# The last four tiles of a routed feed-forward stage cut from 256 rows to 128

### Which function is being tuned?

```python
logits = jnp.einsum('bsh,eh->bse', x, Wr)
top_v, top_i = jax.lax.top_k(jax.nn.softmax(logits, axis=-1), 2)
top_v = top_v / jnp.sum(top_v, axis=-1, keepdims=True)
out = jnp.zeros_like(x)
for e in range(8):
    w_e = jnp.sum(jnp.where(top_i == e, top_v, 0.0), axis=-1)
    h = jax.nn.gelu(jnp.einsum('bsh,mh->bsm', x, W1[e]) + b1[e], approximate=False)   # m: 1024
    out = out + (jnp.einsum('bsm,hm->bsh', h, W2[e]) + b2[e]) * w_e[..., None]
```

### What does the change do?

The tiles are counted in halves: 19 tiles of 256 rows, and 4 of 128 rows behind them. An expert whose number of 128-row halves is odd has its last half in one of the four single tiles, as long as there are any. The single tiles load the same 2 MB of weights; their transposes, up products, gelus, splits of hidden values, down products, results and output adds cover 128 rows. The table is made in two passes (`spread`), the second behind the weight split of the first tile.

```diff
+SINGLES = 4
+HALF_TILES = (TOKENS * CHOICES + EXPERTS2 * (P - 1)) // P
+PAIRS = max((HALF_TILES - odd) // 2 + max(0, odd - SINGLES) for odd in range(EXPERTS2 + 1))
+TILES = PAIRS + SINGLES        # 19 + 4
...
# ScalarE
-                        act.activation(bank[u][:, h * TILE:(h + 1) * TILE], bank[u][:, h * TILE:(h + 1) * TILE], ACT.Gelu,
+                        act.activation(bank[u][:, h * TILE:h * TILE + n * P], bank[u][:, h * TILE:h * TILE + n * P], ACT.Gelu,
...
# VectorE
+            link(dve.tensor_scalar(r_half, r_end, -float(P), None, ALU.add))
+            link(dve.tensor_tensor(r_cmp, r_half..., con[:, C_TILE_ROWS:C_TILE_ROWS + 8]..., ALU.is_gt))
+            link(dve.tensor_reduce(r_full, r_cmp, AX_X, ALU.add))
+            link(dve.tensor_tensor(r_odd, r_tiles, r_full, ALU.subtract))
+            link(dve.tensor_tensor_scan(r_alone, ones_w[:, 0:E8], r_odd, 0.0, ALU.mult, ALU.add))
+            link(dve.scalar_tensor_tensor(r_alone, r_alone, float(SINGLES), r_odd, ALU.is_le, ALU.mult))
+            link(dve.tensor_tensor(r_tiles, r_tiles, r_alone, ALU.subtract))
+            def spread(count, first, n, base):
...
# the 14 instructions that made the table before, for the tiles first to first + n
...
+            spread(r_tiles, 0, PAIRS, con[:, C_PLACE:C_PLACE + E8])
             for q in range(QUARTERS):
                 split_lo(W_MO, 0, q)
+            link(dve.scalar_tensor_tensor(r_full, r_full, float(TILE), con[:, C_PLACE:C_PLACE + E8], ALU.mult, ALU.add))
+            spread(r_alone, PAIRS, SINGLES, r_full)
...
# GpSimd
-                for u in range(SUBS):
+                for u in range(n):
                     pool.indirect_dma_start(out=out, ...)
...
# TensorE
-                        last = product(bank[u][:, halves(h)], w, (xt_hi[:, slot, c, :], xt_lo[:, slot, c, :]), c == 0, c == DC - 1)
+                        last = product(bank[u][:, h * TILE:h * TILE + n * P], w,
+                                       (xt_hi[:, slot, c, 0:n * P], xt_lo[:, slot, c, 0:n * P]), c == 0, c == DC - 1)
...
-                    for s in range(SUBS):
+                    for s in range(n):
                         last = product(bank[4 + slot][:, s * D:(s + 1) * D], (h_hi[:, u, at], h_lo[:, u, at]), w, ...)
```

More of the change, by code:

```diff
@@ L45 @@
 TILE = 256
-TILES = (TOKENS * CHOICES + EXPERTS2 * (TILE - 1)) // TILE
+SINGLES = 4
+HALF_TILES = (TOKENS * CHOICES + EXPERTS2 * (P - 1)) // P
+PAIRS = max((HALF_TILES - odd) // 2 + max(0, odd - SINGLES) for odd in range(EXPERTS2 + 1))
+TILES = PAIRS + SINGLES
 SUBS = TILE // P
@@ L50 @@
 SLOTS = EXPERTS2 * TOKENS + TILE
+assert PAIRS == 19 and TILES <= 24
 ROW = D + 2
@@ L63, with subs_of, subs_through @@
 ROUTED = CHOICES * SUBS
+def subs_of(t):
+    return SUBS if t < PAIRS else 1
+def subs_through(t):
+    return sum(subs_of(i) for i in range(t % 2, t + 1, 2))
 CV = 8
@@ L95, in program @@
         spare = sb("spare", [P, P], BF16)
-        small = sb("small", [P, 530])
+        small = sb("small", [P, 562])
         te_sb = sb("te_sb", [P, 2 * TE], I32)
@@ L230, in program, with both @@
         b2w = take(2 * SUBS, D).rearrange("p (s u) d -> p s u d", u=SUBS)
+        def both(a, n):
+            return a.rearrange("p (c n) -> p c n", c=2)[:, :, 0:n * P]
         xt_hi, xt_lo = (a[:, :, 0:2 * TILE].rearrange("p c (s n) -> p s c n", s=2) for a in (act_hi, act_lo))
@@ L253, in program @@
         r_tiles, r_end, r_begin, r_te, r_base, r_cmp = take(E8), take(E8), take(E8), take(TE), take(TE), take(E8, 8)
+        r_half, r_full, r_odd, r_alone = (take(E8) for _ in range(4))
         take = pieces(big, 2 * n_reg)
@@ L267, in load_profile, with load_tokens @@
             queue.dma_start(cond_raw[:, b, :], cond_w[bass.ds(prof, 1), :, :].rearrange("a p n -> p (a n)")).then_inc(cond_in[b // 2], 16)
-        def load_tokens(queue, t, at):
+        def load_tokens(queue, t, at, n=SUBS):
             row = queue.value_load(te_sb[0:1, bass.ds(t + TE, 1)], min_val=0, max_val=SLOTS - TILE)
-            queue.dma_start(xt[:, at, :, :], routed_x[bass.ds(row, TILE), :].rearrange("(u p) r -> p u r", p=P))\
+            queue.dma_start(xt[:, at, 0:n, :], routed_x[bass.ds(row, n * P), :].rearrange("(u p) r -> p u r", p=P))\
                  .then_inc(xt_in[at], 16)
@@ L316, in _, with load_tile @@
                     load_weights(w_ex[bass.ds(kind + k, 1), :, :].rearrange("a p n -> p (a n)"), W_EX + 2 * b + k)
-            def load_tile(t, at, t_before):
+            def load_tile(t, at, t_before, n=SUBS):
                 e = sp.value_load(te_sb[0:1, bass.ds(t, 1)], min_val=0, max_val=EXPERTS2 - 1)
@@ L331, in load_tile @@
                 if at > 1 or t_before is not None:
-                    load_tokens(sp, t, at)
+                    load_tokens(sp, t, at, n)
                 quarter(2)
@@ L348, in _ @@
                 load_tile(t, t % XT, t // 2 - 1)
-            with sp.Fori(1, (TILES - PEELED) // XT) as i:
+            with sp.Fori(1, (TILES - PEELED) // XT - 1) as i:
                 for j in range(XT):
                     load_tile(XT * i + PEELED + j, (PEELED + j) % XT, 2 * i + (PEELED + j) // 2 - 1)
-            sp.wait_ge(added[0], 16 * SUBS * (TILES - TILES // 2))
-            sp.wait_ge(added[1], 16 * SUBS * (TILES // 2))
+            sp.wait_ge(experts_done, 2)
+            sp.wait_ge(tiles_done, 2)
+            for t in range(PAIRS, TILES):
+                load_tile(t, t % XT, t // 2 - 1, 1)
+            sp.wait_ge(added[0], 16 * subs_through(TILES - 1))
+            sp.wait_ge(added[1], 16 * subs_through(TILES - 2))
         @block.scalar
@@ L568, in _, with tokens_hi, routed_step @@
                 split_hi(W_MO, 0, q)
-            def tokens_hi(t, slot):
+            def tokens_hi(t, slot, n=SUBS):
                 act.wait_ge(tokens_ready, t + 1)
-                act.activation(xt_hi[:, slot, :, :], bank[6].rearrange("p (c n) -> p c n", c=DC), ACT.Copy).then_inc(tokens_hi_done, 1)
-            def routed_step(t, slot, at, n_in, last):
+                act.activation(xt_hi[:, slot, :, 0:n * P], both(bank[6], n), ACT.Copy).then_inc(tokens_hi_done, 1)
+            def routed_step(t, slot, at, n_in, last, n=SUBS):
                 act.wait_ge(b_in[at], 32 * n_in)
@@ L578, in routed_step @@
                     if u == 1 and not last:
-                        tokens_hi(t + 1, 1 - slot)
+                        tokens_hi(t + 1, 1 - slot, n)
                     act.wait_ge(moe_ready, t * UNITS + u + 1)
                     for h in range(2):
-                        act.activation(bank[u][:, h * TILE:(h + 1) * TILE], bank[u][:, h * TILE:(h + 1) * TILE], ACT.Gelu,
+                        act.activation(bank[u][:, h * TILE:h * TILE + n * P], bank[u][:, h * TILE:h * TILE + n * P], ACT.Gelu,
                                        bias=b1r[:, at, 2 * u + h:2 * u + h + 1]).then_inc(moe_gelu, 1)
                     act.wait_ge(moe_gelu, 2 * (t * UNITS + u) + 2)
-                    act.activation(h_hi[:, u, :], bank[u][:, :], ACT.Copy).then_inc(moe_hi, 1)
+                    act.activation(both(h_hi[:, u, :], n), both(bank[u], n), ACT.Copy).then_inc(moe_hi, 1)
                     if not last:
@@ L596, in _ @@
             for t in range(TILES - XT, TILES):
-                routed_step(t, t % 2, t % XT, t // XT + 1, t == TILES - 1)
+                routed_step(t, t % 2, t % XT, t // XT + 1, t == TILES - 1, 1)
         @block.vector
@@ L960, in _ @@
             link(dve.tensor_reduce(r_tiles, r_cmp, AX_X, ALU.add))
[L961 to L977, removed]
+            link(dve.tensor_scalar(r_half, r_end, -float(P), None, ALU.add))
+            link(dve.tensor_tensor(r_cmp, r_half.unsqueeze(2).to_broadcast([P, E8, 8]),
+                                   con[:, C_TILE_ROWS:C_TILE_ROWS + 8].unsqueeze(1).to_broadcast([P, E8, 8]), ALU.is_gt))
@@ new lines, in _ @@
+            link(dve.tensor_reduce(r_full, r_cmp, AX_X, ALU.add))
[4 more added lines that the diff above has]
+            def spread(count, first, n, base):
+                link(dve.tensor_tensor_scan(r_end, ones_w[:, 0:E8], count, 0.0, ALU.mult, ALU.add))
+                link(dve.tensor_tensor(r_begin, r_end, count, ALU.subtract))
+                past, own, rows_at = (a[:, first:first + n, :] for a in (r_past, r_own, r_from))
+                iota_t = con[:, C_IOTA:C_IOTA + n].unsqueeze(2).to_broadcast([P, n, E8])
+                dve.tensor_tensor(past, r_end.unsqueeze(1).to_broadcast([P, n, E8]), iota_t, ALU.is_le)
+                link(dve.tensor_tensor(own, r_begin.unsqueeze(1).to_broadcast([P, n, E8]), iota_t, ALU.is_le))
+                link(dve.tensor_reduce(r_te[:, first:first + n], past, AX_X, ALU.add))
+                link(dve.tensor_scalar(r_te[:, first:first + n], r_te[:, first:first + n], float(E8 - 1), None, ALU.min))
+                dve.tensor_copy(te_sb[:, first:first + n], r_te[:, first:first + n]).then_inc(experts_done, 1)
+                dve.tensor_tensor(own, own, past, ALU.subtract)
```

(82 more changed lines are left out.)

### Where does the old version spend its time?

How to read it: one execution, slowest core, us unless ns; L and a number is a source line. 1 busy time by engine, 2 the same in 40 slices (tenths; PEclk the granted TensorE clock), 3 DMA queues, 4 the chain that set the end, 5 groups by cost and what they waited for, 6 DMA issues and landing times.

```text
span 964.4 us, 16076 instructions
## 1 busy us (share of the span) xinstructions
PE 913.5 (95%) x6037; PEld 829.5 (86%) x6037; DVE 534.6 (55%) x929; ACT 490.0 (51%) x797; POOL 234.5 (24%) x135
## 2 busy tenths in 40 slices
PE   6999998999999999999999999982999999999995
PEld 3778776888888888889999999981899999999995
DVE  4754446322232234225467667655677777777772
ACT  4533234322242223225455555532788888888882
POOL 2010003030010000001112333323144444444443
PEclk9799999899999999999999999995899999999998
DMA  7210003979223002004455655404788888888873
GB/s 252 63 54 1 1 1 125 267 177 268 63 88 130 0 1 88 0 0 137 151 165 182 197 176 183 135 34 158 230 231 234 235 229 233 232 230 230 232 177 33
DMA packets 55552, 135.60 MB, mean 141 GB/s; under 512 B 8680, under 2 KB 25832, under 8 KB 55502
## 3 DMA queue, kind: packets, MB, share of 16 engines
q1 hardware_dynamic: 43150, 107.48, 36.6%
q0 software_dynamic: 12352, 27.43, 12.8%
HBM read 105.10 MB, written 29.79 MB: 140 GB/s over the span
## 4 chain that ended last, share of the span: by engine, by line
PE 90%; DVE 4%; DMA 2%; ACT 2%; issue 1%; POOL 0%; POOLq 0%; SPq 0%; DVEq 0%; ACTq 0%
PE bank L1145 28%; PE bank L1147 27%; PE bank L1146 27%; PE bank L1509 1%; PE bank L1446 1%; PE bank L1184 1%; DMA routed_x<-rows,small 1%; PE bank L1274 1%; PE bank L1355 1%; DMA big<-routed_x 1%; PE bank L1192 1%; PE bank L1212 1%; PE bank L1427 1%; DVE big L862 0%; DMA big<-in_xT 0%
## 5 line engine op out<-in xcount | busy, mean ns | idle before, releaser
L1145 PE MATMUL bank<-act_hi,w_hi 128*128 128x256 f32 (+2 forms) x912 | 293.6, 322 | 3.2 <-DVE act_lo L983 1.4
L1147 PE MATMUL bank<-act_hi,w_lo 128*128 128x256 f32 (+2 forms) x912 | 287.2, 315 | 0.0
L1146 PE MATMUL bank<-act_lo,w_hi 128*128 128x256 f32 (+2 forms) x912 | 287.1, 315 | 0.0
L624 DVE SCALAR_TENSOR_TENSOR h_lo<-bank,h_hi 128x512 fp32r<-128x512 f32 x192 | 132.3, 691 | 275.5 <-ACT h_hi L368 275.4
L368 ACT ACTIVATE h_hi<-bank 128x512 fp32r<-128x512 f32 x192 | 114.5, 598 | 328.4 <-PE bank L1147 267.4
L1145 PEld LDWEIGHTS bank<-act_hi,w_hi 128*128 128x128 f32 x912 | 175.3, 192 | 15.9 <-DVE act_lo L983 1.8
L1146 PEld LDWEIGHTS bank<-act_lo,w_hi 128*128 128x128 f32 x912 | 175.6, 193 | 10.1
L1147 PEld LDWEIGHTS bank<-act_hi,w_lo 128*128 128x128 f32 x912 | 175.2, 192 | 10.5
L1145 PE MATMUL bank<-h_hi,w_hi 128*128 128x512 f32 (+1 forms) x512 | 179.3, 350 | 2.7 <-DVE h_lo L624 2.7
L1146 PE MATMUL bank<-h_lo,w_hi 128*128 128x512 f32 (+1 forms) x512 | 172.9, 338 | 0.0
L1147 PE MATMUL bank<-h_hi,w_lo 128*128 128x512 f32 (+1 forms) x512 | 172.8, 337 | 0.0
(11 more groups left out here) (161 smaller groups left out, 946.9 us busy)
## 6 DMA issues: line engine op xcount, KB each, us to landing
raw<-in_w_moe SPq DMA_DIRECT2D x92, 512.0 KB, 4.8
raw<-in_w_ex SPq DMA_DIRECT2D x64, 512.0 KB, 4.0
routed_x<-rows POOLq DMA_DIRECT2D x2, 8385.0 KB, 43.3
raw<-in_w_sh SPq DMA_DIRECT2D x12, 512.0 KB, 4.1
big<-routed_x SPq DMA_DIRECT2D x23, 258.0 KB, 3.9
big<-in_moe_b SPq DMA_DIRECT2D x23, 128.0 KB, 5.4
big<-in_cond_w SPq DMA_DIRECT2D x8, 260.0 KB, 4.0
big<-in_xT SPq DMA_DIRECT2D x4, 512.0 KB, 5.0
```

What stands on the lines that cost most here:

```text
L624: dve.scalar_tensor_tensor(h_lo[:, u % RING, :], bank[u % RING][:, :], 0.0, h_hi[:, u % RING, :].bitcast(F32), ALU.max, ALU.subtract).then ...
L1145: pe.matmul(out, a_hi, b_hi, start=start, stop=False, skip_group_check=True)
L1146: pe.matmul(out, a_hi, b_lo, start=False, stop=False, skip_group_check=True)
L1147: return pe.matmul(out, a_lo, b_hi, start=False, stop=stop, skip_group_check=True)
```

### What were the times without the change?

| | |
|---|---|
| median of 3 runs | 967.88 us (966.87 to 968.12) |
| profiled execution, own time | 966.21 us |
| its span in the trace | 964.4 us |
| PE busy | 913.5 us (95%) |
| weight load (PEld) busy | 829.5 us (86%) |
| VectorE busy | 534.6 us (55%) |
| ScalarE busy | 490.0 us (51%) |
| mean granted TensorE clock | 0.971 |

### What was predicted before the run?

TensorE was taken to bound the tile stage at 12.00 us a tile; 11.4 us saved in the four tiles and 1.9 at the end, less 2.3 at the start, net 11.0, gave 957.0 us, range 953.5 to 961.5.

### What happened to the run time?

Slower: a run takes 0.59% more time than it did.

| | before | after |
|---|---|---|
| median | 967.22 us (965.83 to 968.12, 5 runs) | 972.57 us (972.25 to 973.7, 5 runs) |
| ratio | | 1.0059, 95% interval 1.0044 to 1.0073 |
| profiled execution, own time | 966.21 us | 972.43 us |
| its span | 964.4 us | 970.6 us |
| PE busy | 913.5 us | 915.8 us, with 102 matmuls fewer |

What follows compares the result with a forecast made beforehand.

Steps and rivals of the forecast that it cites:

- A single tile needs 8.4 us of TensorE: Each single tile: 48 up matmuls at 0.112 us, 24 down at 0.117, about 0.2 for transposes; 8.4 us.
- Two of the four tiles are bound by transfers, 9.3 us each: Last four tiles: 2.1 of 2.8 MB are weights, so transfers shrink only to about 9.2 us, binding two tiles.
- About 1 us of exposed waits: Last four tiles: 1 us of waits added to 8.5 + 9.3 + 9.3 + 8.5, making 36.6 us.
- The clock might fall to half, 15 us a tile, 979 us in all: Rival: shorter units leave TensorE waiting, clock halves, 0.21 us a matmul; four tiles 60 instead of 48 us; chance slower 0.07.
- The first tile starts 2.3 us later: Stage start: extra chained VectorE instructions cost 4.2 us; with 1.92 us of slack, the first tile starts 2.3 us later.
- 1.9 us gained at the end: Kernel end: one output add of two goes, 1.6 us and an issue gap, 1.9 us saved.

### Why was the prediction wrong?

The main cause of the measured outcome: with tiles of 8.5 us in place of 12 us, the load of the last tile's rows came 3.0 us late, TensorE stood idle, its granted clock fell from 1.00 to 0.50, and the 128-row work behind it ran at half clock up to its last two matmuls. That cost 3.0 us of waiting and 13.5 us of clock. With nothing changed but a buffer of its own for those rows, the kernel took 957.19 us instead of 972.57; with the wait kept and extra matmuls put into it, 958.93 us.

Point by point:

- *A single tile needs 8.4 us of TensorE, because up products of 128 columns start 0.11 us apart and only the down product halves.* Right: with the late rows cured, the transposes of two successive single tiles start 8.5 us apart (920.05 and 928.57 us) at the full clock. The four tiles, from the first product of the first to the last matmul, then took 37.7 us, where they had taken 50.1 in the kernel before: 12.4 us gained, where 11.4 had been forecast.
- *Two of the four tiles are bound by transfers, 9.3 us each.* Too dear: 1.6 us for this and 1 us of waits were forecast; with the late rows cured both together cost about 1.6 us (37.7 - 4 x 8.5, less 2.1 us of work left over from the tile before), 0.83 us of it one wait for rows.
- *About 1 us of exposed waits.* This step failed: the changed kernel's TensorE waited 0.65 and 2.99 us for rows, 3.6 us, and the second wait brought 13.5 us of half clock, for which the sum had no term. The sum took each transfer's size and share, but not the chain that a transfer hangs on: a tile's rows go into the buffer of the tile four before it, which is free only when that tile's output adds have landed. The add took 7.29 us to land and the load behind it 3.67 us. From VectorE's results of that tile to the last tile's transposes the whole chain took 15.9 us (915.53 to 931.45); with tiles of 256 rows there had been 17.4 us for it (912.68 to 930.07), with the short ones TensorE was ready after 12.9 us (928.46).
- *The clock might fall to half, 15 us a tile, 979 us in all; chance with the slower side 0.07.* This was the mechanism that came, and it was given too little weight. The even 12.00 of 12.00 us busy said that TensorE does not wait at 12 us a tile, not how much room there was. The price was right at 0.21 us a matmul (though 12 us on 967.9 make 980 rather than 979); it held for the last tile and most of the one before instead of all four.
- *The first tile starts 2.3 us later, through both passes of the table.* Size nearly right (2.7 us by the traces), the place only in part: moved behind the first tokens' low part, the second pass cost nothing and TensorE's idle time there was 1.41 us as before the change, so the first pass had fitted into the slack.
- *1.9 us gained at the end, with one output add of two gone.* 1.5 us, from the last matmul to the end of the span.

So the forecast of 957.0 us is nearly the time of the kernel without the late load, 957.19 us. That nearness is in part luck: the gain in the tiles was 1.0 us larger than forecast, while the start and the end came out 0.4 us worse each. What it lacked was the chain of that load, and what a short idle time costs with such tiles behind it.

The Trainium skill, "TensorE: Matmul & The Clock Gate", section "HAM oscillation — how this bites in real kernels", tells of thin matmuls whose waits for DMA let the clock drop, so that each next piece starts slow. The trace agrees: the drop falls into the 3.0 us wait for rows (0.82 over that stretch, 0.50 behind it). The Trainium skill, on the same page in the section "What's actually happening", lets the clock follow how busy TensorE has lately been. Here the trace differs, and the measurement decides: TensorE was printed as busy for 8.00 of 8.00 us at a clock of 0.50, and the clock did not come back until the last two matmuls, 29.5 us behind the wait.

### What carries over to other kernels?

When a change makes a step of a pipeline shorter, list for each load what frees its buffer, add up that chain from the rows (here an output add of 7.3 us and a load of 3.7 us), and set it against the new time of a step rather than the old one. Then price an idle time of TensorE together with the clock behind it: look in the trace for how soon the clock came back after an earlier stall, and whether the work that would follow this one is of the same form. A short last tile can reuse space that its own shortness leaves free, which here took the wait away at no cost.

### What did the runs show of the hardware?

- A single tile's work held the full clock but did not regain it. With the late load gone it ran at 1.00 from the first single tile to the end, 37.7 us; after a fall it stayed at 0.50 for 29.5 us, and rose only under the last two of 18 matmuls of 256 columns that ended the work; in another execution it stayed there for some 12 us until 13 matmuls of 512 columns came, after which it was 1.00 again and stayed so. Tiles of 256 rows regained it 3 us after a longer idle time (5.9 us) had ended. Which property of the stream makes the difference these runs do not tell apart.
- Idle times of 0.65 and 0.83 us in single tiles left the clock alone; in one of 2.99 us it fell, and 2 us after one of 1.47 us had ended.
- At half clock the float matmuls with 128 and with 256 moving columns both start 0.21 us apart; at the full clock 0.11 and 0.12 us. With a new stationary operand for each matmul, half the columns save next to nothing at either clock.
